# Routed experts in four parts: two banks by two halves of the tokens, in blocks of 32 slots, with fixed weights kept in SBUF

## The chip, the core and the metric

The kernel runs on one core of one Trainium2 chip. A core has a matrix engine (PE, TensorE), a vector engine (DVE), a scalar engine (ACT), GpSimd (POOL) and SyncE (SP), which share an on-chip memory (SBUF) and a matmul accumulator (PSUM). SP, ACT and POOL each have a queue from which DMA transfers are issued. The metric is the device time of one execution in microseconds (us). Everything is float32.

## The reference, cut to what matters

The model embeds image patches and text into 32 x 48 = 1536 tokens of 192 numbers, then applies attention, a routed feed-forward layer, a second attention and a slot layer, each added to its input. The change is mostly in the routed layer, and a little in the attention ahead of it:

```python
w_fk, _ = topk_sparsify(jax.nn.softmax(logits_fk, axis=-1), 4)   # 4 of 128 per token
w_rk, _ = topk_sparsify(jax.nn.softmax(logits_rk, axis=-1), 4)
all_h = jnp.einsum('bsd,ndr->bsnr', x, f_know)       # 128 matrices 192 x 128
h     = jnp.einsum('bsnr,bsn->bsr', all_h, w_fk)
all_out = jnp.einsum('bsr,nrd->bsnd', h, r_know)     # 128 matrices 128 x 192
out     = jnp.einsum('bsnd,bsn->bsd', all_out, w_rk)
```

Only the four chosen experts of a token have a weight other than zero, so each bank (`f_know`, then `r_know`) needs 1536 x 4 token rows, each multiplied by one expert's matrix.

## The kernel before, in words

**Attention** (`attend`) runs over 16 pairs of batch elements. For each pair PE makes two kinds of scores (`scores`), turns the softmax weights of the pair before (`weights_turned`), makes `keys` for the pair after next, multiplies with the values (`values`) and mixes the heads (`mixed`). ACT squares and copies scores out of PSUM (`first_scores`, `grass_scores`), copies the turned weights (`weights_out`) and takes the exponential and the root. DVE prepares masked queries (`query_rows` QX, `grass_rows` GX), the Riemannian term (`riemannian`), the maximum and the normalising. SP clears the four slot tables in DRAM meanwhile.

**Routing** (`route`): the tokens are 12 tiles of 128. PE makes logits for both banks; DVE strikes out the top four in chunks of three tiles (`struck(f, c)`), and `placed(f)` computes for each of a bank's 6144 (token, expert) rows its row in a slot table. It needs matrix products of PE on the way (`counts`: per-expert counts, block starts and ranks). A bank's slot table has `BLOCKS` = 224 blocks of `SLOT` = 64 rows. Block e < 128 belongs to expert e (a *fixed* block, whose weights are known when the kernel is built); blocks 128 to 223 take what is left over (*chosen* blocks, whose expert is a number in `eid` that only the run finds out). After `pos_set[0]` POOL starts to scatter token rows into `x_slots`, one indirect DMA for each tile and choice (`scatter`, 48 in all). `FIRST_TILES` = 7 of the 12 tiles are scattered in this block of the program, the rest in the next.

**The experts** (`routed`): for each of two banks there are 28 groups of four tiles of 128 slot rows, that is eight blocks of 64. A group is loaded (`load_x`, SP), turned by PE into PSUM (`turned`), copied by ACT (`turned_out`), multiplied (`product`, two tiles at a time, each block with its own matrix as the moving operand), copied by DVE (`out_rows`) and stored (ACT). Fixed weights are loaded by SP (`load_static`) into buffers `ws` and, for 12 groups, ahead of time into the space of `got`. Chosen weights are 96 loads of 96 KB for each bank; each needs its expert's number read from SBUF first (`value_load`, a TENSOR_LOAD), and SP and ACT issue half of them each (`load_chosen`), up to `RING` = 8 groups ahead.

The work of the banks is strictly in sequence, through DRAM tables and POOL: 48 scatters into `x_slots`; 28 groups; 48 gathers from `f_slots`; DVE adds four weighted rows for each token (`hf`); 48 scatters into `g_slots`; 28 groups; 48 gathers from `r_slots`; DVE adds them to the residual `h3` and normalises, a quarter of the tokens at a time. Then `slots`, the last stage, begins behind a barrier of all engines.

In the views, `psT` holds turned tiles, `psO` products, `rd_xb` loaded slot rows, `rd_wd` chosen weights, `rd_ws` fixed weights, `rd_got` gathered rows.

## Time and profile before

| | us |
|---|---|
| median of 3 runs (lowest, highest) | 1289.07 (1285.31, 1308.47) |
| the profiled execution, its whole time | 1290.77 |
| the profiled execution, span of the core | 1289.0 |

| engine | busy us (share of the span) | instructions |
|---|---|---|
| PE | 741.2 (57%) | 7013 |
| DVE | 575.4 (45%) | 1482 |
| ACT | 289.1 (22%) | 518 |
| POOL | 239.9 (19%) | 238 |

The span is 1.8 us less than the whole time of the same execution. The DMA engines moved 222.46 MB at a mean of 173 GB/s. "Busy" counts an engine's own instructions; DMA-issuing and register instructions are not in it. The shares are means over stages with different limits, so they say little by themselves: what matters is which wait ends last in each stage, and the rows further down are read for that.

### The profile page before, as it was taken

The page shows a single profiled execution, that of the slowest core. Times are in us where ns is not written, and L with a number is a line of the kernel's source. Part 1 is how long each engine was busy: PE and PEld are TensorE (multiplying, and loading weights), DVE is VectorE, ACT ScalarE, POOL GpSimd, SP SyncE. Part 2 cuts the span into 40 slices and gives each one's busy share as a digit, 9 for nine tenths or more (in the row PEclk, how much of TensorE's full clock was granted, in tenths as well). Part 3 has the DMA queues.
Part 4 walks back from the last instruction along what each step waited for, and adds up shares of the span by engine and source line. Part 5 has one row for each costly group of instructions (what it writes and reads, how often), then busy time and mean ns, then how long its engine had stood idle before and what let it go on. Part 6 is the DMA issues. An engine that isn't in the chain of part 4 may idle for free. (4 is left out here: it accounts for less than half of the span.)

```text
span 1289.0 us, 18368 instructions
## 1 busy us (share of the span) xinstructions
PE 741.2 (57%) x7013; PEld 468.5 (36%) x7013; DVE 575.4 (45%) x1482; ACT 289.1 (22%) x518; POOL 239.9 (19%) x238
## 2 busy tenths in 40 slices
PE   6974993606999967220499800007760049966663
PEld 2433751404777745110266500004440028332232
DVE  6644459985788837882022201102333425321212
ACT  1112333302677633011133200001220014100000
POOL 5002000001111100264100077770007600000000
PEclk9995996956899968665699955558995568988886
DMA  9013030009500003016899931518962259899984
GB/s 303 4 37 81 1 50 0 0 13 373 220 2 2 3 17 111 23 63 214 323 331 312 334 89 51 193 51 311 373 237 74 67 147 415 365 426 428 428 343 89
DMA packets 111189, 222.46 MB, mean 173 GB/s; under 512 B 32064, under 2 KB 78304, under 8 KB 106496
## 3 DMA queue, kind: packets, MB, share of 16 engines
q1 hardware_dynamic: 72768, 176.82, 38.1%
q10 hardware_dynamic: 30400, 28.49, 6.7%
q0 software_dynamic: 7936, 16.00, 4.3%
q8 instruction: 55, 0.90, 0.3%
q14 instruction: 30, 0.25, 0.1%
HBM read 166.87 MB, written 54.39 MB: 172 GB/s over the span
## 5 line engine op out<-in xcount | busy, mean ns | idle before, releaser
L1660 PE MATMUL psT<-keep_ident,rd_xb 128*128 128x128 f32 (+1 forms) x336 | 62.6, 298 | 203.2 <-DMA rd_xb<-g_slots 142.1
L1785 DVE COPY rd_yb<-psO 128x256 f32<-128x256 f32 (+1 forms) x112 | 55.0, 491 | 236.1 <-PE psO L1698 150.7
L1660 PEld LDWEIGHTS psT<-keep_ident,rd_xb 128*128 128x128 f32 (+1 forms) x336 | 35.2, 140 | 229.6 <-DMA rd_xb<-g_slots 144.6
L1728 ACT ACTIVATE rd_xT<-psT 128x256 f32<-128x256 f32 (+1 forms) x104 | 48.5, 481 | 310.6 <-PE psT L1660 286.0
L1603 POOL DMA_INDIRECT rd_got<-f_slots,keep_pos x48 | 47.1, 981 | 139.6 <-DMA f_slots<-rd_yb 125.3
L1603 POOL DMA_INDIRECT rd_got<-r_slots,keep_pos x48 | 50.5, 1053 | 108.4 <-DMA r_slots<-rd_yb 94.1
L1118 POOL DMA_INDIRECT x_slots<-keep_rows_in,keep_pos x48 | 47.5, 989 | 124.4 <-DVE keep_pos L1439 91.1
L913 PE MATMUL psY<-S,mix 128*96 128x288 f32 x192 | 59.0, 464 | 1.6 <-DVE GX L1034 1.6
L2004 PE MATMUL pss<-w_s,hT_s 128*32 128x192 f32 x768 | 43.2, 384 | 22.6 <-DMA w_s<-in_slot_w 22.6
L1118 POOL DMA_INDIRECT g_slots<-hf,keep_pos x48 | 49.3, 1028 | 14.6 <-issue 14.6
L2117 DVE COPY hrow_s<-pss 128x384 f32<-128x384 f32 x32 | 16.4, 553 | 78.8 <-PE pss L1984 78.8
L1698 PE MATMUL psO<-rd_wd,rd_xT 96*64 96x128 f32 (+1 forms) x576 | 49.2, 301 | 0.0
L1715 PE MATMUL psT<-keep_ident,rd_yb 128*96 128x128 f32 x12 | 3.5, 428 | 74.8 <-DVE rd_yb L482 74.8
L2060 ACT ACTIVATE hT_s<-hT_s 128x768 f32<-128x768 f32 x16 | 13.5, 843 | 144.2 <-DVE hT_s L2125 144.2
L1979 PE MATMUL pss<-w_s,xsT_s 128*32 128x384 f32 x128 | 32.0, 579 | 22.7 <-DMA w_s<-in_slot_w 21.6
L896 PE MATMUL psSc<-keep_qkT,QX 96*48 96x48 f32 x768 | 21.4, 214 | 39.8 <-DVE QX L1028 39.8
L868 POOL TENSOR_TENSOR aq<-keep_kn,keep_qn4c 128x576 f32<-128x576 f32 x16 | 18.4, 1149 | 137.2 <-DVE wq L1042 137.2
L913 PEld LDWEIGHTS psY<-S,mix 128*96 128x96 f32 x192 | 34.4, 186 | 23.2 <-issue 7.0
L2004 PEld LDWEIGHTS pss<-w_s,hT_s 128*32 128x32 f32 x768 | 27.5, 127 | 42.0 <-DMA w_s<-in_slot_w 30.7
L246 PE MATMUL psH<-quad,w1g 128*128 128x512 f32 x72 | 35.5, 636 | 4.8 <-DMA side<-in_x_sides 4.8
L661 PE MATMUL psf<-wvT,xst 96*48 96x192 f32 x128 | 24.9, 353 | 21.9 <-ACT xst L701 21.9
L1817 DVE SCALAR_TENSOR_TENSOR keep_oT_all<-rd_got,keep_w,keep_oT_all 128x192 f32<-128x192 f32 x48 | 16.2, 413 | 45.5 <-DMA rd_got<-r_slots,keep_pos 45.5
(354 smaller groups left out, 1634.1 us busy)
## 6 DMA issues: line engine op xcount, KB each, us to landing
w_s<-in_slot_w SPq DMA_DIRECT2D x32, 2304.0 KB, 29.3
x_slots<-zeros SPq DMA_DIRECT2D x12, 896.0 KB, 12.4
rd_xb<-x_slots SPq DMA_DIRECT2D x28, 384.0 KB, 7.3
r_slots<-rd_yb ACTq DMA_DIRECT2D x28, 384.0 KB, 4.9
g_slots<-zeros SPq DMA_DIRECT2D x8, 896.0 KB, 21.1
f_slots<-rd_yb ACTq DMA_DIRECT2D x28, 256.0 KB, 5.8
rd_xb<-g_slots SPq DMA_DIRECT2D x28, 256.0 KB, 5.1
rd_ws<-in_f_static SPq DMA_DIRECT2D x8, 576.0 KB, 9.5
```

The costliest lines, as they stand in the source:

```text
L246: return nc.tensor.matmul(psH[m][:], w1g[:, g, part, 128 * m:128 * m + 128], patches(g, part), start=(g == 0 and part == 0), stop=(g == GC ...
L661: last = nc.tensor.matmul(out, xst[:, u, half, SEQ * bb:SEQ * bb + SEQ], wv_[:, half, :], start=(half == 0), stop=(half == 1))
L896: last = nc.tensor.matmul(psS[64 * half:64 * half + SEQ, kind, bb, SEQ * c:SEQ * c + SEQ], rows[:, half, SEQ * bb + 8 * c:SEQ * bb + 8 * c ...
L913: last = nc.tensor.matmul(Yv[:, bb, :], mix[:, k, :], S[k][:, bb, :], start=(k == 0), stop=(k == 1))
L1118: nc.gpsimd.indirect_dma_start(slots_in, bass.IndirectOffsetOnAxis(pos[:, 2 * i + bank, k:k + 1], 0), rows, None).then_inc(scat, 16)
L1603: nc.gpsimd.indirect_dma_start(got[bank][:, i, k, :], None, SLOTS_OUT[bank], bass.IndirectOffsetOnAxis(pos[:, 2 * i + bank, k:k + 1], 0)). ...
L1660: last = nc.tensor.transpose(psT[n % 4][0:rows, at:at + 128], xb[G % ROWBUFS][:, lo:lo + rows], ident[:])
L1698: last = nc.tensor.matmul(psO[n % 4][SLOT * s:SLOT * s + SLOT, out * j:out * j + out], xT[n % 4][0:hw, at:at + SLOT], ring[0:hw, lo:lo + out],
L1728: last = nc.scalar.activation(xT[n % 4][0:rows[0], 0:2 * each], psT[n % 4][0:rows[0], 0:2 * each], ACT.Copy)
L1785: op.tensor_copy(yb[G % ROWBUFS][:, cols * h:cols * h + cols], psO[n % 4][:, 0:cols]).then_inc(y_sb, 1)
L1979: nc.tensor.matmul(ps[c][at:at + B, 0:SHID // 2], x[:, 0, :], w1[u][:, 3 * i, cols], start=True, stop=False)
L2004: last = nc.tensor.matmul(ps[4][B * e:B * e + B, 0:D], hT[:, c, e, :], w2[u][:, HCH * e + c, :], start=(c == 0), stop=(c == HCH - 1))
```

## The change

`SLOT` goes from 64 to 32 and `BLOCKS` stays 224, now for each *half* of the tokens (tiles 0 to 5, tiles 6 to 11). So there are four parts, in the order bank 0 half 0, bank 0 half 1, bank 1 half 0, bank 1 half 1, each with 14 groups of four tiles, a group being 16 blocks of 32. The slot rows are as many as before. The chosen loads become 96 for each part, 384 in all instead of 192.

- `route` places each half on its own: `placed(u)` for u = 0 to 3, each with its own counts on PE. POOL's first scatter now needs only `struck(0, 0)`, `struck(0, 1)` and `placed(0)`. `FIRST_TILES` is 10. The embedding transpose and ACT's `deviations(1)` move, so that `features(0)` no longer stands behind `deviations(1)`.
- SP loads the fixed weights of the first ten groups already during `route`, the other four at the start of `routed`. They stay for both halves; in part 1 each group's place is reloaded for bank 1 as soon as its product is done.
- `RING` is 3. Of eight chosen loads of a group SP issues five and ACT three.
- POOL's order is gathers and scatters by half; the last two groups of gathers need the DVE to have read the buffer, which holds one half now.
- In `attend`, ACT's square comes before the turned weights' copy and the first scores' copy after it, and DVE makes GX before the Riemannian term.

```diff
-SLOT = 64
+SLOT = 32
 BLOCKS = 224
-FIRST_TILES = 7
+FIRST_TILES = 10
@@ attend, ACT
                 if i + 1 < PAIRS:
-                    first_scores(i + 1)
+                    squared_scores(i + 1)
                 if i:
                     weights_out(i - 1, 1)
                 if i + 1 < PAIRS:
+                    first_scores(i + 1)
                     grass_scores(i + 1)
@@ route, DVE
-            for c in range(CHUNKS):
-                struck(0, c)
+            struck(0, 0)
+            struck(0, 1)
             v.wait_ge(c_in, 4 * 16)
             placed(0)
             owners(0)
-            for c in range(CHUNKS):
-                struck(1, c)
+            struck(0, 2)
+            struck(0, 3)
             owners_out(0)
             placed(1)
             owners(1)
...
@@ routed
-        NG, RING, ROWBUFS, AHEAD = GROUPS_OF_SLOTS, 8, 4, 12
+        NG, RING, ROWBUFS, PARTS = GROUPS_OF_SLOTS, 3, 4, 4
+        ALL = PARTS * NG
...
-                if i % 2 == part:
-                    at = bank * OVERFLOW + place
+                if (i % 8 in (1, 4, 6)) == share:
+                    at = part * OVERFLOW + place
@@ routed, POOL
+            for part in range(PARTS):
+                bank, half = divmod(part, 2)
+                stored(pool, part)
+                for i in range(HT * half, HT * half + HT):
+                    if part and i % TPG == 0:
+                        read = TPG * TOPK * (2 * part - 1 + i // TPG % 2)
+                        if part < 3:
+                            pool.wait_ge(acc, read)
+                        else:
+                            pool.wait_ge(acc3, read - FT * TOPK)
...
@@ routed, SP
+            for G in range(ALL):
+                part, bank, g = where(G)
+                if g + ROWBUFS < NG:
+                    sp.wait_ge(t_ps, 2 * G + 2)
+                    load_x(G + ROWBUFS)
+                sp.wait_ge(y_ps, 2 * G + 2)
+                if part == 1:
+                    load_fixed(sp, FIXED[1], g, fixed(g), fixed_in[g])
+                if G + RING < ALL:
+                    load_chosen(sp, G + RING, 0)
+                if NG <= g + ROWBUFS and G + ROWBUFS < ALL:
+                    load_x(G + ROWBUFS)
@@ routed, PE, product (fixed_feature likewise)
-                        for s in range(2):
+                        for s in range(BPT):
@@ routed, DVE
+            for part in range(PARTS):
+                for n in range(2 * NG):
+                    out_rows(2 * NG * part + n)
+                    if part in (1, 2) and n in (10, 18):
+                        features_joined(2 * (part - 1) + (n == 18))
```

`load_x` waits, at the first group of a part, for the scatters of that half (`scat`). `BPT` is 4, the blocks in a tile.

POOL's whole order from the first scatter to the end of the experts, before:

```order
L1118 DMA x_slots<-keep_rows_in,keep_pos 14336x192 x28
L1495 UNCONDITIONAL_BRANCH
L1594 UNCONDITIONAL_BRANCH
L1118 DMA x_slots<-keep_rows_in,keep_pos 14336x192 x20
L1603 DMA rd_got<-f_slots,keep_pos 128x128 x48
L1118 DMA g_slots<-hf,keep_pos 14336x128 x48
L1603 DMA rd_got<-r_slots,keep_pos 128x192 x48
```

and now:

```order
L1123 DMA x_slots<-keep_oT_all,keep_pos 7168x192 x40
L1524 UNCONDITIONAL_BRANCH
L1636 UNCONDITIONAL_BRANCH
L1123 DMA x_slots<-keep_oT_all,keep_pos 7168x192 x8
L1651 DMA rd_got<-f_slots,keep_pos 128x128 x24
L1123 DMA g_slots<-keep_xT_all,keep_pos 7168x128 x24
L1651 DMA rd_got<-f_slots,keep_pos 128x128 x24
L1123 DMA g_slots<-keep_xT_all,keep_pos 7168x128 x24
L1651 DMA rd_got<-r_slots,keep_pos 128x192 x48
```

The instructions are as many; the gathers and scatters of bank 0's results are cut into halves, and 12 more scatters stand ahead of the branch into `routed`.

SP's queue in bank 0, one group from a load of slot rows to the next, before (`rd_wd` are chosen weights):

```order
L1616 DMA rd_xb<-x_slots 128x768
L1584 TENSOR_LOAD keep_eid
L1585 ISA
L1585 DMA rd_wd<-in_f_know 96x256
L1584 TENSOR_LOAD keep_eid
L1585 ISA
L1585 DMA rd_wd<-in_f_know 96x256
```

and now, in part 1, where the fixed weights of bank 1 come in as well (`keep_fixed`; the slot rows go to `keep_h_all`, the space of the residual):

```order
L1667 DMA keep_h_all<-x_slots 128x768
L1546 DMA keep_fixed<-in_r_static 128x2304
L1621 TENSOR_LOAD keep_eid
L1622 ISA
L1622 DMA rd_wd<-in_f_know 96x256
L1621 TENSOR_LOAD keep_eid
L1622 ISA
L1622 DMA rd_wd<-in_f_know 96x256
L1621 TENSOR_LOAD keep_eid
L1622 ISA
L1622 DMA rd_wd<-in_f_know 96x256
```

The three rows of a chosen load now stand five times in a group (three are shown), where they stood twice.

## Rows read from the trace of the kernel before

**Rows 1.** Busy time by stretch; last columns: granted PE clock, DMA share, GB/s.
```profile
core 0: us, PE busy (x) PEld busy (x) DVE busy (x) ACT busy (x) POOL busy (x), PEclk, DMA share, GB/s
592.00:629.50 37.50, 0.00 (x0) 0.00 (x0) 0.06 (x1) 0.00 (x0) 19.40 (x20) 0.50 1.00 368
629.50:736.00 106.50, 106.43 (x1120) 69.27 (x1120) 23.36 (x55) 33.79 (x64) 0.00 (x0) 0.98 1.00 312
736.00:872.50 136.50, 0.05 (x2) 0.00 (x0) 15.08 (x50) 0.00 (x0) 96.42 (x96) 0.51 0.33 107
872.50:958.00 85.50, 71.13 (x560) 41.63 (x560) 30.68 (x55) 19.96 (x56) 0.00 (x0) 0.94 0.94 332
900.00:930.00 30.00, 23.62 (x189) 13.52 (x186) 10.04 (x19) 6.05 (x17) 0.00 (x0) 0.95 1.05 378
958.00:1049.50 91.50, 6.04 (x24) 4.20 (x24) 29.37 (x109) 5.96 (x17) 50.54 (x48) 0.52 0.29 85
```

**Rows 2.** POOL in order of time: start, length, instruction, idle time before it.
```profile
743.25 0.98 POOL L1603 DMA_INDIRECT rd_got<-f_slots,keep_pos  x1 [125.26 <-DMA f_slots<-rd_yb]
...
804.95 1.01 POOL L1118 DMA_INDIRECT g_slots<-hf,keep_pos  x1 [0.30 <-issue]
...
867.66 0.96 POOL L1118 DMA_INDIRECT g_slots<-hf,keep_pos  x1 [0.30 <-issue]
962.71 0.98 POOL L1603 DMA_INDIRECT rd_got<-r_slots,keep_pos  x1 [94.09 <-DMA r_slots<-rd_yb]
...
1026.61 0.96 POOL L1603 DMA_INDIRECT rd_got<-r_slots,keep_pos  x1 [0.30 <-issue]
```

**Rows 3.** The queues of SP and ACT in order of time.
```profile
707.82 1.11 SPq L1585 DMA_DIRECT2D rd_wd<-in_f_know  x2
708.98 0.45 SPq L1616 DMA_DIRECT2D rd_xb<-x_slots  x1
...
593.08 6.44 ACTq L1585 DMA_DIRECT2D rd_wd<-in_f_know  x8
```

**Rows 4.** DMA issues of the page: count, KB each, median us to landing.
```profile
rd_wd<-in_f_know SPq DMA_DIRECT2D x48, 96.0 KB, 5.2
g_slots<-hf,keep_pos POOLq DMA_INDIRECT x48, 2.2
```

**Rows 5.** PE in order of time: bank 0, bank 1, then the last stage.
```profile
702.60 1.09 PE L1698 MATMUL psO<-rd_wd,rd_xT 96*64 96x128 f32 x16
...
704.19 1.54 PE L1670 MATMUL psO<-rd_got,rd_xT 128*64 128x128 f32 x16
705.66 0.66 PE L1660 MATMUL psT<-keep_ident,rd_xb 128*128 128x128 f32 x4
...
945.95 0.87 PE L1698 MATMUL psO<-rd_wd,rd_xT 128*64 128x192 f32 x8
...
1106.14 2.16 PE L2004 MATMUL pss<-w_s,hT_s 128*32 128x192 f32 x48
```

**Rows 6.** Attention, one pair, all engines in order of time.
```profile
444.02 0.64 ACT L992 ACTIVATE pT<-psX 48x576 f32<-48x576 f32 x1
...
444.70 1.53 PE L936 MATMUL psX<-pT,keep_v_all 48*32 48x96 f32 x24 [0.59 <-ACT pT L992]
444.78 1.35 DVE L1034 TENSOR_TENSOR GX<-psY,mask 96x1152 f32<-96x1152 f32 x1
...
446.19 3.15 PE L913 MATMUL psY<-S,mix 128*96 128x288 f32 x12
```

**Rows 7.** Routing: PE, then DVE, in order of time.
```profile
498.55 5.27 PE L1208 MATMUL psr<-keep_xT,Wf 96*128 96x384 f32 x8 [4.95 <-ACT keep_xT L1301]
...
519.06 1.75 DVE L1405 SCALAR_TENSOR_TENSOR mark<-hot,first 128x1536 f32<-128x1536 f32 x1
...
524.87 0.29 DVE L1414 SCALAR_TENSOR_TENSOR start<-psr,beyond 128x128 f32<-128x128 f32 x1 [2.98 <-PE psr L1242]
...
592.21 0.06 DVE L1787 MEMSET rd_eps<- 128x1 f32 x1 [3.88 <-PEq L452]
```

More of the change, by code:

```diff
@@ new lines, in struck, with placed @@
+                    n = i - HT * half
+                    ch.then(op.tensor_tensor(cum[f][:, half, n + 1], cum[f][:, half, n], hot[f][:, i], ALU.add))
+            def placed(u):
+                f, half = divmod(u, 2)
+                mine = slice(HT * half, HT * half + HT)
+                op.memset(junk[:, 0:1], 0.0).then_inc(cums[u], 1)
+                wide = first[:].unsqueeze(1).to_broadcast([128, HT, NEUR])
+                ch.mark(op.scalar_tensor_tensor(out=place[f][:, mine, :], in0=hot[f][:, mine, :], scalar=CHOSEN, in1=wide,
+                                                op0=ALU.mult, op1=ALU.add))
+                v.wait_ge(c_ps[u], 1)
+                ch.then(op.tensor_scalar(cnt[u][:], ps[5][:, 0:1], float(SLOT - 1), None, ALU.add))
+                ch.then(op.tensor_copy(cnti[u][:, 0:1], cnt[u][:]))
+                ch.then(op.tensor_scalar(cnti[u][:, 1:2], cnti[u][:, 0:1], SLOT.bit_length() - 1, None, ALU.arith_shift_right))
+                ch.then(op.tensor_copy(nbf[u][:], cnti[u][:, 1:2]))
+                ch.then(op.tensor_scalar(nbf[u][:], nbf[u][:], -1.0, 0.0, ALU.add, ALU.max))
+                op.tensor_copy(nbw[u][:], nbf[u][:].to_broadcast([128, NEUR])).then_inc(nb[u], 1)
+                v.wait_ge(st_ps[u], 1)
+                ch.then(op.scalar_tensor_tensor(out=start[u][:], in0=ps[4][:, 0:NEUR], scalar=float(SLOT),
@@ L1422, in placed @@
                                                     op0=ALU.is_ge, op1=ALU.mult))
-                    last = op.tensor_tensor(three, three, rank, ALU.add)
-                    last.then_inc(r_sb[f], 1)
-                    v.wait_ge(r_sb[f], c + 1)
-                    ch.then(op.tensor_tensor(three, three, more, ALU.add))
+                    op.tensor_tensor(three, three, rank, ALU.add).then_inc(r_sb[u], 1)
+                    v.wait_ge(r_sb[u], n + 1)
+                    ch.wait()
+                    ch.then(op.tensor_tensor(three, three, ranked[:], ALU.add))
@@ L1489, in _ @@
             owners(1)
+            struck(1, 0)
+            struck(1, 1)
+            owners_out(1)
+            placed(2)
+            owners(2)
+            struck(1, 2)
+            struck(1, 3)
             numbered(0)
+            owners_out(2)
+            placed(3)
+            owners(3)
             numbered(1)
-            owners_out(1)
+            owners_out(3)
             weighted(0)
@@ L1651, in turned @@
                 G, h = divmod(n, 2)
-                bank, g = divmod(G, NG)
+                part, bank, g = where(G)
                 if h == 0:
@@ L1675, in product @@
                 G, h = divmod(n, 2)
-                bank, g = divmod(G, NG)
-                hw, parts, out = HW[bank], PARTS[bank], W_OUT[bank]
-                static, chosen = slot_blocks(g)
-                buf, loaded, before, _ = home(G)
-                weights = {(j, s): (buf, i) for i, (j, s, _) in enumerate(static)}
+                part, bank, g = where(G)
+                hw, pieces, out = HW[bank], PIECES[bank], W_OUT[bank]
+                own, chosen = slot_blocks(g)
+                weights = {(j, s): (fixed(g), i) for i, (j, s, _) in enumerate(own)}
                 weights |= {(j, s): (wd[G % RING], i) for i, (j, s, _) in enumerate(chosen)}
                 if h == 0:
-                    pe.wait_ge(loaded, 16 * (before + 1))
+                    pe.wait_ge(fixed_in[g], 16 * (bank + 1))
                 else:
@@ L1722, in turned_out @@
                 G, h = divmod(n, 2)
-                bank, g = divmod(G, NG)
-                each = PARTS[bank] * 128
+                part, bank, g = where(G)
+                each = PIECES[bank] * 128
                 rows = [columns(bank, g, 2 * h + j)[0][1] for j in range(2)]
@@ L1749, in _ @@
                 load_chosen(act, G, 1)
-            for bank in range(2):
-                for G in range(bank * NG, (bank + 1) * NG):
-                    turned_out(2 * G)
-                    turned_out(2 * G + 1)
-                    if G % NG:
-                        after(G - 1)
-                after((bank + 1) * NG - 1)
+            for G in range(ALL):
+                if G and G % NG == 0:
+                    after(G - 1)
+                turned_out(2 * G)
+                turned_out(2 * G + 1)
+                if G % NG:
+                    after(G - 1)
+            after(ALL - 1)
             def unit_rows_out(g):
@@ L1779, in out_rows @@
                 G, h = divmod(n, 2)
-                bank = G // NG
+                bank = where(G)[1]
                 cols = 2 * W_OUT[bank]
@@ L2167, in build @@
         gathered = [ctx.enter_context(nc.semaphore(f"gathered{g}")) for g in range(2)]
[L2168 removed]
+        scat = [[ctx.enter_context(nc.semaphore(f"scattered{bank}_{half}")) for half in range(2)] for bank in range(2)]
+        fixed_in = [ctx.enter_context(nc.semaphore(f"fixed_in{g}")) for g in range(GROUPS_OF_SLOTS)]
         gath = [[ctx.enter_context(nc.semaphore(f"routed_in{bank}_{g}")) for g in range(4)] for bank in range(2)]
```

374 lines of the change are left out of this document (180 added, 194 removed).

## The prediction

> **What bounds it now.** I read the stretches first, since the change rewrites one third of the program and leaves the rest. The experts run from 592 us to 1049.5 us. In that time PE works in two stretches only, 629.5 to 736 (bank 0) and 872.5 to 958 (bank 1); between them and behind them it does nothing, 136.5 us and 91.5 us long, and the reader is to see POOL's busy time there: 96.4 us and 50.5 us [rows 1]. POOL in order of time shows why: 48 gathers from 743.25 to 804.95, 48 scatters to 868.6, later 48 gathers from 962.71 to 1027.6 [rows 2]. Each is one issue of about 1 us and a gap of 0.3 us, back to back, so a gather costs 61.7/48 = 1.29 us, a scatter 63.7/48 = 1.33 us, a gather of the wider rows 64.9/48 = 1.35 us. POOL's issue rate, not the DMA engines (share 0.33 and 0.29), sets these stretches. In front of bank 0 it is the DMA engines instead: share 1.00 at 368 GB/s for 37.5 us, while 9.2 MB of fixed weights and 48 chosen loads come in ahead of the slot rows [rows 1]. In bank 0 PE is busy 106.4 of 106.5 us, 3.8 us a group; in bank 1 71.1/28 = 2.5 us a group out of 3.05, with the DMA share at 0.94 [rows 1].
>
> So the chain is: weights by DMA, PE, POOL, DMA and PE mixed, POOL.
>
> **The change, part by part.**
>
> *PE's own work.* There are twice as many block products, each with half the columns of the array. A product of two chosen tiles in bank 0 is 16 records (8 matmuls, the records come in twos) in about 1.02 us, from one start to the next; two fixed tiles take 1.47 us, one half-group of turns 0.59 us [rows 5]. The stationary operand is 64 wide there, so two blocks share the array. The nearest row for 32 wide is in the last stage: 48 records (24 matmuls) of 192 columns in about 2.1 us, that is four matmuls in 0.35 us, where bank 1 now spends 0.8 us on four of 64 wide, 0.40 us a pair [rows 5]. Four share the array where two did, so a tile's time stays or falls a little. I take PE unchanged: 4.0 us for a group with three fixed tiles, 3.8 us otherwise in bank 0, 2.5 us in bank 1. Bounds: nothing, and a doubling of the products if four don't overlap at 128 columns.
>
> *SP's issue.* Two chosen loads take 1.11 us from the first issue to the end of the second, of which a last issue is 0.32 us, so one costs 0.79 us of queue, with its TENSOR_LOAD; a load of slot rows costs 0.45 us [rows 3]. Five and one: 4.4 to 4.45 us a group (three and one for the first four groups of a part: 2.8 us). This is above PE's 3.8 us and well above 2.5 us: **SP becomes the bound of parts 0, 2 and 3.** ACT has three at 0.87 us (8 in 6.44 us) [rows 3], a store and two copies, 0.36 + 1.2 us: 4.1 us, just under. Part 0 is 4 x 4.0 + 10 x 4.45 = 60.5 us (before, half of bank 0: 53 us).
>
> *DMA in part 1.* Slot rows in and out are 14 x 0.655 MB, chosen weights 96 x 0.098 MB, fixed weights of bank 1 12.6 MB, POOL's gathers and scatters of half 0 3.1 MB, `h3` 1.2 MB: 35.5 MB. The rates seen under load are 312 GB/s (bank 0, PE as bound, so a lower bound), 378 GB/s (900 to 930) and 368 GB/s (592 to 629.5) [rows 1]. That gives 114 us, 94 us and 96 us. SP is also held for some us at the tenth group, waiting for the first scatters into `g_slots`. I take 100 us, near the two rows with the engines full. *A page's limit beside it:* the Trainium skill (DMA: Bandwidth & Descriptors, Specifications) gives about 358 GB/s for HBM per core; by it the part is 99 us. The row of 378 GB/s is above that limit, so the rows decide.
>
> *POOL's transfers.* Those of half 0 in bank 0 (24 gathers, 24 scatters) lie beside part 1, whose 100 us cover 7.2 + 30.9 + 31.8 + 2.2 = 72 us. The 7.2 us are from the last product (736.05) to the first gather, which waits for the store [rows 1, 2], the 2.2 us the landing [rows 4]. Those of half 1 lie beside part 2, which takes SP 4 x 2.8 + 10 x 4.45 = 56 us: cover is 16 us short, so **part 3 starts on POOL's clock, not SP's**: 72 us after part 1 ends. Part 3 is then 56 us of SP's issue and 6 us for the last chosen load (5.2 us to landing [rows 4]) and its product. The gathers of bank 1's half 0 lie beside part 3. Only 24 are left behind it: 4.7 us for the store, 32.4 us. DVE's join of half 0 goes beside them. From the last gather to the next stage it was 1049.7 - 1027.6 = 22.1 us, and stays.
>
> *The start.* DVE sets the end of `route` (592.2) [rows 7]. `features(0)` waited 4.95 us for ACT [rows 7]; with `deviations(1)` behind it, -5 us. `placed` was 17.3 us a bank: 5.8 us to `start` [rows 7], four chunks, a tail. For a half I count 3.8 us to `start` (half the multiply, half the PE wait of 2.98 us), two chunks of 2.4 us, a tail and `owners`: 10.9 us, four times, 43.5 against 35.5, and two more `owners_out` of 0.5 us: +9 us. POOL's 40 scatters (51 us) start at about 510 and are done before that end. Behind it SP issues nine chosen loads (7.1 us), 3.1 MB of fixed weights (8.5 us at 368 GB/s) and the first slot rows (2.4 us): PE starts 18 us after the barrier instead of 37.3 us. Bounds: 13 us (4.7 MB at 368 GB/s) and 37 us.
>
> *Attention.* PE waits 0.59 us a pair for ACT's copy of the turned weights, and the mixing starts just when GX is done (446.13) [rows 6]. One ACT step ahead of that copy goes (0.53 us), GX comes 1.2 us earlier. So 0.53 us x 14 pairs = -7.5 us; bounds 0 and 0.59 x 16 = 9.4 us. A further gain is excluded: PE has no other idle time in the pair.
>
> **The sum**, in the profile's own time (span 1289.0): barrier 592.2 - 7.5 - 5 + 9 = 588.7; PE starts 606.7; part 0 ends 667.2; part 1 767.2; half 1 scattered 767.2 + 72.1 = 839.3; part 3 ends 839.3 + 56 + 6 = 901.3; gathers end 938.4; next stage 960.5, where it was 1049.7. That is -89.2 us, a span of 1199.8; the profiled run was 1290.8 in all, 1.7 us above the median shown, so against the median 1289.07 - 89.2 = **1200 us**.
>
> **The rivals.**
> 1. *Less than I take.* Part 0 runs at PE's pace (55 us), part 1 at 378 GB/s or above (94 us or less), the start at its lower bound (-5 us): -17 us, about 1182. For it: 428 GB/s does not occur in the experts, but 378 does; against it: SP's 0.79 us is very regular.
> 2. *The queues are slower than 4.45 us.* A ring of three leaves a chosen load 3P - 1.1 us (P the group's time) for SP's 4 us and the landing. At 5.2 us [rows 4] it fits (12.2 against 9.2). If ACT's or SP's issues stretch to 5.5 us a group, parts 0 and 3 take 10 x 1.05 us more each: about 1221.
> 3. *Four blocks don't overlap.* Products double: bank 0 6.3 us a group, part 0 +27 us, part 1 88 us and still under DMA's 100, bank 1 3.9 us and under SP's 4.45: about 1227. Against: the row of 24 matmuls in 2.1 us.
> 4. *PE's clock falls.* Between the banks the granted clock is 0.51 of full speed (1.2 of 2.4 GHz), and it is 0.98 where PE has no gaps [rows 1]; with gaps of 0.6 us in three it was 0.94. If gaps of 40% in part 1 bring 1.2 GHz throughout, bank 0 is 7.8 us a group, 109 us for part 0 and for part 1, part 3 +4: about 1262, the same within 2%.
> 5. *The other side: the short ring starves PE.* Before, eight groups were ahead, now three, and the chosen loads stand on SP's queue behind slot rows and fixed weights. Time per group is then (4 + 1.1 + landing)/3. At a landing of 18 us parts 0 and 3 lose all 89 us (7.7 us a group); from 21 us on the kernel is over 2% slower, about 1318. For it: fixed weights issued into a full queue do land late; against: 5.2 us is the median with the engines at 1.00 [rows 1, 4].
>
> **Chances.** Forecast 0.55, rival 1 0.13, rival 2 0.13, rival 3 0.06, rival 4 0.07, rival 5 0.06. A measurement of this kernel tells about 2% (26 us) from no change: faster is below 1263. Faster 0.87, same 0.07, slower 0.06. The forecast's own terms span 114 and 94 us in part 1, and 13 to 25 us at the start; with rivals 1 to 3 that is 1172 to 1240.
>
> **What would show it.** SP's queue without gaps at 4.4 us a group in part 0, PE waiting for `rd_wd`; part 1 near 100 us at a DMA share of 1 and a rate of 350 to 380 GB/s; a hole on PE of some 15 us ahead of part 3, ended by the load behind the last `g_slots` scatter; 24 gathers alone at the end; the attention's pair at 8.9 us instead of 9.46. It is wrong if part 1 shows under 320 GB/s, if PE's products of four blocks take over 0.5 us a set, or if the first group waits over 25 us.

## The result and the profile after

The changed kernel takes 1219.32 us (median of 4 runs, 1209.93 to 1231.56) where the kernel before took 1292.74 us on the same chip; the ratio is 0.943, 95% interval 0.932 to 0.953. It was run again with later experiments: 1218.09 us, ratio 0.948 (0.936 to 0.960). The forecast was 1200 us with a range of 1172 to 1240: the sign and the range hold, the number is 19 us too low.

First the stretches of the experts in the profiled execution (span 1220.6 us), against [rows 1]. Columns as there: busy us of each engine, PE's granted clock, the DMA engines' share and rate.

```profile
core 0: us, PE busy (x) PEld busy (x) DVE busy (x) ACT busy (x) POOL busy (x), PEclk, DMA share, GB/s
604.50:671.00 66.50, 57.56 (x1014) 33.86 (x1014) 11.47 (x28) 16.75 (x32) 0.00 (x0) 0.90 0.88 264
671.00:686.00 15.00, 13.10 (x244) 7.14 (x243) 2.94 (x7) 4.88 (x12) 6.65 (x7) 1.00 0.97 296
686.00:708.00 22.00, 7.03 (x96) 3.65 (x92) 1.27 (x3) 1.79 (x3) 16.32 (x18) 0.66 1.08 319
708.00:725.00 17.00, 11.12 (x144) 6.42 (x144) 4.64 (x16) 2.38 (x4) 6.22 (x7) 0.70 1.06 288
725.00:784.50 59.50, 39.80 (x535) 22.79 (x536) 8.89 (x26) 7.73 (x13) 17.07 (x18) 0.70 1.06 307
784.50:861.00 76.50, 45.25 (x506) 21.45 (x506) 23.86 (x54) 10.08 (x28) 47.53 (x48) 0.75 0.90 298
861.00:928.00 67.00, 45.22 (x502) 21.17 (x500) 15.35 (x28) 10.28 (x28) 22.99 (x24) 0.73 0.93 300
928.00:987.00 59.00, 6.14 (x28) 4.20 (x24) 29.10 (x109) 5.96 (x17) 26.38 (x24) 0.50 0.30 87
```

Part 0 is the first row, part 1 the next four, then parts 2 and 3 and the tail. The 136.5 us between the banks, in which PE had nothing to do, are gone: POOL's busy time now stands in rows in which PE works too. What is not there is a rate above 320 GB/s: the DMA engines are busy 0.97 to 1.08 of part 1 and move 288 to 319 GB/s, where bank 1 before had 332 and, in one stretch, 378.

What PE waited for from 600 to 960 us (in all, times, longest):

```profile
PE psT L1709 <- DMA keep_h_all<-x_slots: 44.6, 2, 40.8
PE psO L1748 <- DMA rd_wd<-in_f_know: 41.9, 14, 8.7
...
PE psO L1748 <- DMA rd_wd<-in_r_know: 23.4, 15, 3.1
PE psO L1748 <- ACT rd_xT L1776: 18.4, 13, 4.3
```

The first is mostly the start. Behind it stand the chosen weights, 65 us over both banks. Before, PE did not wait for them in its first 55 us of bank 0 at all (630 to 685.5 us; the last number is PE's idle time ahead of these products):

```profile
L1698 PE MATMUL psO<-rd_wd,rd_xT 96*64 96x128 f32 x160 | 11.8, 281 | 0.0
```

POOL, SP's queue and PE at the seams between the parts (start, length, instruction, idle time before it and what ended it):

```profile
677.53 0.98 POOL L1651 DMA_INDIRECT rd_got<-f_slots,keep_pos  x1 [82.22 <-DMA f_slots<-rd_yb]
716.95 1.01 POOL L1123 DMA_INDIRECT g_slots<-keep_xT_all,keep_pos  x1 [9.45 <-DVE keep_xT_all L1843]
752.30 0.97 POOL L1123 DMA_INDIRECT g_slots<-keep_xT_all,keep_pos  x1 [20.32 <-DVE keep_xT_all L1843]
792.67 0.98 POOL L1651 DMA_INDIRECT rd_got<-f_slots,keep_pos  x1 [25.39 <-DMA f_slots<-rd_yb]
```
```profile
855.85 0.33 SPq L1667 DMA_DIRECT2D keep_h_all<-g_slots  x1
```
```profile
858.55 0.69 PE L1709 MATMUL psT<-keep_ident,keep_h_all 128*128 128x128 f32 x2 [8.93 <-DMA keep_h_all<-g_slots]
```

The gathers of half 1 begin 8.2 us after part 1's end at 784.5. The last scatter ends at 854.5; SP issues part 3's first slot rows at 855.85, and PE, which stood 8.93 us for them, goes on at 858.55. That is the forecast hole, at the forecast place, with 9 us instead of 16.

### The profile page after: what moved, and what is told of

It reads as the page before. It is cut to its first block and busy times, and to the rows that moved or that the text cites. A ratio compares the mean times of both kernels' runs of the same rounds, so it can differ in the third digit from the quotient of the medians.

```text
span 1220.6 us, 21887 instructions
## 1 busy us (share of the span) xinstructions
PE 781.0 (64%) x8377; PEld 474.0 (39%) x8377; DVE 582.4 (48%) x1522; ACT 289.5 (24%) x518; POOL 236.3 (19%) x238
## 5 line engine op out<-in xcount | busy, mean ns | idle before, releaser
L1709 PE MATMUL psT<-keep_ident,keep_h_all 128*128 128x128 f32 (+1 forms) x336 | 74.0, 339 | 56.3 <-DMA keep_h_all<-x_slots 44.6
L1748 PE MATMUL psO<-rd_wd,rd_xT 96*32 96x128 f32 (+1 forms) x1152 | 63.8, 364 | 65.3 <-DMA rd_wd<-in_f_know 41.9
L1709 PEld LDWEIGHTS psT<-keep_ident,keep_h_all 128*128 128x128 f32 (+1 forms) x336 | 40.6, 158 | 95.7 <-DMA keep_h_all<-x_slots 45.5
L1123 POOL DMA_INDIRECT x_slots<-keep_oT_all,keep_pos x48 | 47.7, 994 | 114.0 <-DVE keep_pos L1458 72.5
L1748 PEld LDWEIGHTS psO<-rd_wd,rd_xT 96*32 96x32 f32 (+1 forms) x1152 | 37.2, 133 | 83.1 <-DMA rd_wd<-in_f_know 46.1
L1123 POOL DMA_INDIRECT g_slots<-keep_xT_all,keep_pos x48 | 46.7, 974 | 43.8 <-DVE keep_xT_all L1843 29.8
L2057 PE MATMUL pss<-w_s,hT_s 128*32 128x192 f32 x768 | 40.8, 369 | 22.1 <-DMA w_s<-in_slot_w 22.1
L914 PE MATMUL psY<-S,mix 128*96 128x288 f32 x192 | 52.9, 427 | 0.6 <-DVE GX L1039 0.4
L2032 PE MATMUL pss<-w_s,xsT_s 128*32 128x384 f32 x128 | 31.5, 571 | 24.8 <-DMA w_s<-in_slot_w 23.7
L2113 ACT ACTIVATE hT_s<-hT_s 128x768 f32<-128x768 f32 x16 | 13.5, 842 | 140.7 <-DVE hT_s L2178 140.7
L1721 PE MATMUL psO<-keep_fixed,rd_xT 128*32 128x128 f32 (+1 forms) x768 | 40.6, 311 | 5.2 <-ACT rd_xT L1776 2.5
L914 PEld LDWEIGHTS psY<-S,mix 128*96 128x96 f32 x192 | 31.1, 169 | 19.3 <-issue 6.2
L1748 PE MATMUL psO<-keep_fixed,rd_xT 128*32 128x192 f32 x384 | 29.2, 429 | 14.4 <-ACT rd_xT L1776 14.4
```

What stands on the lines that cost most here:

```text
L914: last = nc.tensor.matmul(Yv[:, bb, :], mix[:, k, :], S[k][:, bb, :], start=(k == 0), stop=(k == 1))
L1123: nc.gpsimd.indirect_dma_start(slots_in, bass.IndirectOffsetOnAxis(pos[:, 2 * i + bank, k:k + 1], 0), rows, None).then_inc(scat, 16)
L1709: last = nc.tensor.transpose(psT[n % 4][0:rows, at:at + 128], xb[G % ROWBUFS][:, lo:lo + rows], ident[:])
L1721: last = nc.tensor.matmul(out[SLOT * s:SLOT * s + SLOT], x[lo:hi, at:at + SLOT], buf[lo:hi, w:w + RANK], start=(i == 0), stop=(i == 1))
L1748: last = nc.tensor.matmul(psO[n % 4][SLOT * s:SLOT * s + SLOT, out * j:out * j + out], xT[n % 4][0:hw, at:at + SLOT], ring[0:hw, lo:lo + out],
L2032: nc.tensor.matmul(ps[c][at:at + B, 0:SHID // 2], x[:, 0, :], w1[u][:, 3 * i, cols], start=True, stop=False)
```

## The experiments

Lengths of parts come from one profiled execution each. Two executions of the changed kernel itself differ little but in part 1: 66.6, 113.5, 76.2 and 67.4 us, and 67.7, 106.1, 76.0 and 67.6 us. A difference of under 8 us in part 1 is no evidence. A part's rate times its length gives its bytes.

**Does the gain come from the overlap?** POOL's transfers of bank 0 wait until part 1 is stored, DVE's joins come behind part 1, and part 2 waits for both halves:

```diff
-                stored(pool, part)
+                stored(pool, max(part, 1))
@@ SP, load_x of part 2
                     sp.wait_ge(scat[bank][part % 2], 16 * HT * TOPK)
+                    if part == 2:
+                        sp.wait_ge(scat[1][1], 16 * HT * TOPK)
@@ PE
-                if n + 1 < 2 * ALL:
+                if n + 1 < 2 * ALL and n + 1 != 4 * NG:
                     turned(n + 1)
                 product(n)
+                if n + 1 == 4 * NG:
+                    turned(n + 1)
@@ DVE
-                    if part in (1, 2) and n in (10, 18):
-                        features_joined(2 * (part - 1) + (n == 18))
                 if part == 1:
+                    for g in range(GATHERS):
+                        features_joined(g)
```

> The changed kernel with the overlap of bank 0's results undone: POOL's 48 gathers and 48 scatters start only when part 1 is stored, DVE joins all four quarters behind part 1, and part 2 waits for both halves' scatters (PE turns part 2's first group only behind part 1's last product). Theory: the hiding is the gain. Part 2 starts 7 + 62 + 64 + 5 = 138 us behind part 1 instead of 3 us; parts 1 and 2, without POOL's traffic and its waits beside them, get 5 to 20 us shorter in all: 1219 + 120 = about 1339. Rival: POOL's transfers take nearly as much from the parts they lie beside as they hide, then the parts shrink by 40 us or more and the time is under 1315.

Measured: 1335.6 us, ratio 1.035 (1.031 to 1.040). Without the overlap the change is a loss of 46 us, with it a gain of 73: the hiding is the gain, and the rival, under 1315 us, is out. Part 1 shows a second thing:

```profile
669.00:772.50 103.50, 65.95 (x1004) 37.66 (x1004) 12.00 (x29) 16.67 (x32) 0.00 (x0) 0.79 1.01 286
772.50:845.00 72.50, 0.00 (x0) 0.00 (x0) 6.47 (x25) 0.00 (x0) 52.86 (x55) 0.50 0.17 53
```

With no transfer of POOL's beside it (POOL 0.00), part 1 still takes 103.5 us at a share of 1.01 and only 286 GB/s. So POOL's small rows are not what keeps the rate low.

**What holds part 1?** Bank 1's fixed blocks keep bank 0's weights, so 12.6 MB are not loaded (the fixed products of bank 1 are then not the reference's):

```diff
-                if part == 1:
-                    load_fixed(sp, FIXED[1], g, fixed(g), fixed_in[g])
@@ PE
-            pe.wait_ge(fixed_in[g], 16 * (bank + 1))
+            pe.wait_ge(fixed_in[g], 16)
```

> Bank 1's fixed blocks are multiplied with bank 0's weights, so the 12.6 MB of part 1 are not loaded and its fixed products are not the reference's. Theory D: part 1 has then 22.9 MB, 74 us at the 307 GB/s that it showed, but SP's issue holds it at 4 x 2.8 + 10 x 5 = 61 us, so about 74 to 78 us; POOL's chain of half 0 (72 us) fits beside it; the whole falls by 30 to 38 us, to 1182 to 1190 us. If part 1 is set by something else (POOL's chain and the joins on DVE that stand in its order, 103 us in the run without POOL's transfers), it stays at 95 us or more and the whole above 1200 us.

Measured: 1184.4 us, ratio 0.920 (0.915 to 0.925); part 1 is 77.7 us.

```profile
668.60:746.30 77.70, 59.45 (x1007) 34.28 (x1008) 17.57 (x52) 16.56 (x32) 46.99 (x48) 0.87 0.98 293
```

With a third of its bytes gone, part 1 is 28 to 36 us shorter, and the rate is 293 GB/s where it was 305 and 317. So part 1 is set mostly by its bytes, with POOL's chain inside it. But bytes are not all of it: two runs further down both move 31.2 MB in part 1 instead of 34.6; the one with the late reload takes 99.6 us, the one with fewer bytes in each chosen load 110.2 us, at a share of 1.00 and 284 GB/s. Over all traces part 1 runs at 284 to 324 GB/s; what sets the rate within that range is not shown. (Of the whole's 34 us some are the routing's: the barrier of this profile is at 579.7 us, not 585.)

**What holds parts 0, 2 and 3: SP's queue or the DMA engines?** Five kernels. In what was expected before the runs, Q is the theory that SP's queue with its issue time sets their pace, D that the 16 DMA engines do, R that a ring of three groups is too short for the landing time. Constant expert numbers, on SP and on ACT, so that no TENSOR_LOAD stands ahead of a chosen load (the chosen products are not the reference's):

```diff
-                    e = eng.value_load(eid[0:1, at:at + 1])
                     eng.dma_start(wd[G % RING][0:HW[bank], each * i:each * i + each],
-                                  CHOSEN[bank][bass.ds(e, 1)].rearrange("e p n -> p (e n)")).then_inc(wd_ld[G % RING], 16)
+                                  CHOSEN[bank][at % NEUR:at % NEUR + 1].rearrange("e p n -> p (e n)")).then_inc(wd_ld[G % RING], 16)
```

> The changed kernel, but each chosen load takes an expert whose number is fixed in the program, so its TENSOR_LOAD is gone; the bytes and the number of loads stay (other experts' weights are used, so the result is another). Theory Q (SP's queue bounds parts 0, 2 and 3): a chosen load falls from 0.8-0.9 us of SP's queue to about 0.4 us, five a group, and parts 0, 2 and 3 go from 66, 76 and 67 us to the next limit, 58 to 62 us: 20 to 30 us less in all, about 1193. Theory D (the DMA engines bound all four parts, at about 300 GB/s): the parts stay, less than 8 us in all, 1211 or more.

Measured: 1200.0 us, ratio 0.929 (0.923 to 0.935). Part 0 66.4 us (unchanged), part 2 75.6, part 3 58.3 instead of 67.5. The rows are parts 0 to 3:

```profile
598.80:665.20 66.40, 58.27 (x1013) 34.51 (x1014) 11.47 (x27) 16.90 (x32) 0.00 (x0) 0.89 0.97 264
665.20:772.30 107.10, 70.31 (x1007) 39.38 (x1008) 17.83 (x53) 16.78 (x32) 46.27 (x48) 0.72 1.03 316
772.30:847.90 75.60, 44.84 (x505) 21.36 (x505) 23.62 (x54) 10.09 (x28) 46.30 (x48) 0.70 0.91 311
847.90:906.20 58.30, 41.74 (x502) 19.98 (x502) 15.62 (x29) 10.53 (x28) 23.00 (x24) 0.79 1.00 337
```

In part 0 nothing was gained, though SP now stood 24.8 us waiting for PE's products. In part 3 9 us were gained: PE waits 5.4 us less (for chosen weights 13.9 us instead of 16.1, for ACT's copies 2.4 instead of 5.6), and is busy for 41.7 us instead of 45.2, at a granted clock of 0.79 instead of 0.73. Part 2 is tied to POOL, PE's wait ahead of part 3 grew to 10.7 us. Of the whole's 19 us some 5 lie ahead of the experts, whose barrier is at 579.5 us here.

The edit takes the TENSOR_LOADs from both queues, so its time alone doesn't say which queue was late. The order of issue and use does. In part 0 of the changed kernel, one group's five chosen loads on SP and the product that uses them, the last of the five issued at 644.85:

```profile
640.87 4.30 SPq L1622 DMA_DIRECT2D rd_wd<-in_f_know  x5
648.87 1.08 PE L1748 MATMUL psO<-rd_wd,rd_xT 96*32 96x128 f32 x32 [1.32 <-DMA rd_wd<-in_f_know]
```

With constants the last of five is issued at 636.25:

```profile
634.49 2.22 SPq L1621 DMA_DIRECT2D rd_wd<-in_f_know  x5
648.40 1.08 PE L1747 MATMUL psO<-rd_wd,rd_xT 96*32 96x128 f32 x32 [2.45 <-DMA rd_wd<-in_f_know]
```

In the changed kernel SP issued its last load only 4.0 us ahead of the product that waited for it. Over all such waits of part 0 it is 2.9 to 5.3 us, where ACT issued its last 9.0 to 12.7 us ahead; in part 3 it is 2.8 to 5.6 us and 7.9 to 11.3. So SP's queue was late and ACT's was not. With constants SP issued 12.2 us ahead and PE waited all the same (8.2 to 12.9 us over part 0's waits, 7.6 to 11.6 in part 3): now the transfers themselves are late. The share in part 0 rose from 0.88 to 0.97 at the same 264 GB/s, in part 3 from 0.93 to 1.00 at 337 instead of 300 GB/s.

Fewer bytes: a chosen load brings 64 rows of its 96 or 128, the rest of the buffer is zero (again not the reference's products; the instructions that zero it are left out here):

```diff
-                    eng.dma_start(wd[G % RING][0:HW[bank], each * i:each * i + each],
-                                  CHOSEN[bank][bass.ds(e, 1)].rearrange("e p n -> p (e n)")).then_inc(wd_ld[G % RING], 16)
+                    eng.dma_start(wd[G % RING][0:64, each * i:each * i + each],
+                                  CHOSEN[bank][bass.ds(e, 1)][:, 0:64].rearrange("e p n -> p (e n)")).then_inc(wd_ld[G % RING], 16)
```

> The changed kernel, but each chosen load brings only 64 of its 96 (bank 0) or 128 (bank 1) rows, the rest of the buffer being zero; TENSOR_LOADs, loads and row sizes stay as they are (a third and a half of the chosen weights are left out). 3.1 MB less in each part of bank 0, 4.7 MB less in each of bank 1. Theory D: at about 300 GB/s 10 us less in parts 0 and 1, up to 15 us less in parts 2 and 3, in all 35 to 50 us: about 1177. Theory Q: parts 0, 2 and 3 stay, only part 1 gets 10 us shorter: about 1209.

Measured: 1232.5 us, ratio 0.956 (0.950 to 0.962): 13 to 14 us more than the changed kernel, with fewer bytes. Neither theory expected that, nor that part 1 would not get shorter.

```profile
604.40:681.40 77.00, 60.50 (x1013) 35.21 (x1014) 11.46 (x27) 16.55 (x32) 0.00 (x0) 0.88 0.64 193
868.80:942.20 73.40, 49.20 (x502) 22.28 (x502) 15.63 (x29) 10.19 (x28) 22.97 (x24) 0.66 0.71 216
```

The DMA engines have time (0.64, 0.71), yet parts 0 and 3 grow by 10 and 6 us. In part 0 the issue of a chosen load on SP takes 0.51 us in the mean instead of 0.37, and that of a load of slot rows, which the edit leaves alone, 0.72 instead of 0.43, so that SP's busy time rises by 9.8 us (51.3 to 61.1), about as part 0 does. SP's last chosen load now comes 2.1 to 3.8 us ahead of the product that waits for it. So the edit did not do only what it was made for: it made the queue slower as well. Why the issues take longer is open.

Both edits at once:

> Both edits at once: the expert's number is a constant of the program (no TENSOR_LOAD) and a chosen load brings 64 of the 96 or 128 rows of its matrix (the rest of the buffer is zero), so the chosen products are not the reference's. SP has then 5 x 0.52 + 0.45 = 3.1 us to issue in a group, below PE's 3.8 to 4.0 us, and a group of part 0 moves 18% fewer bytes (8 x 32 KB of 1.44 MB). Theory D (with constants the 16 DMA engines bound part 0 at 66.4 us): part 0 comes down to PE's own pace, 55 to 58 us, part 3 to under 55 us, the whole to 1180 to 1190 us. Theory R (the ring of three is too short for the landing time, whatever the bytes): part 0 stays above 62 us, the whole near 1200 us. Theory Q alone (only the queue's issue time counts) would have brought part 0 to PE's pace with constants already, which it did not; it expects here the same as with constants, 66 us.

Measured: 1195.2 us, ratio 0.931 (0.917 to 0.944).

```profile
606.50:668.10 61.60, 55.20 (x1013) 33.10 (x1014) 11.46 (x27) 16.78 (x32) 0.00 (x0) 0.94 0.90 240
839.90:894.90 55.00, 40.99 (x502) 19.89 (x502) 15.62 (x28) 10.51 (x28) 23.00 (x24) 0.80 0.96 277
```

Part 0 comes down only now, to 61.6 us; 3.1 of these 4.8 us are PE's busy time (55.2 us instead of 58.3, at a clock of 0.94 instead of 0.89). That lies between what theories D and R gave (55 to 58, over 62), so this run alone doesn't tell them apart. The longer ring does:

```diff
-        NG, RING, ROWBUFS, PARTS = GROUPS_OF_SLOTS, 3, 4, 4
+        NG, RING, ROWBUFS, PARTS = GROUPS_OF_SLOTS, 4, 4, 4
```

> RING is 4 instead of 3, nothing else. Theory Q and theory D (SP's issue or the DMA engines set the pace of parts 0, 2 and 3): nothing changes but a few us, 1213 to 1222 us; part 0 within 2 us of 66.6. Theory R (a chosen load does not land in time in a ring of three): the time per group falls by up to a quarter, part 0 to 58 us or less, part 3 to 60 us, the whole to about 1200 us. If the ring also smooths part 1, where PE waited 8.7 us for one load behind fixed weights, 3 to 6 us more.

> Constant expert numbers (no TENSOR_LOAD; the chosen products are not the reference's) with RING 4 instead of 3. With constants alone part 0 took 66.4 us and part 3 58.3 us, though SP had time to spare. Theory D (the DMA engines set the pace there): a longer ring changes nothing, part 0 65 to 68 us, part 3 57 to 60 us, the whole within 4 us of 1200. Theory R (with the queue out of the way, the ring of three is the next limit): part 0 58 us or less, part 3 52 us, the whole about 1188 us.

Measured: 1217.3 us with the ring alone, ratio 0.948 (0.939 to 0.956), parts 67.3, 110.5, 75.7 and 65.1 us; with constants 1207.6 us, ratio 0.940 (0.935 to 0.944), parts 67.7, 105.2, 75.8 and 57.5 us. The ring alone is no gain that can be told; with constants the whole is 7.6 us above the run with the short ring, outside the 4 us that D allowed, but the parts are within 2 us. Its experts start at 604.7 us where the other's started at 598.8, ahead of any ring. What PE waited for in part 0 is the evidence, first of the changed kernel, then of the ring of four alone, then of constants with it:

```profile
PE psO L1748 <- DMA rd_wd<-in_f_know: 8.1, 5, 3.3
```
```profile
PE psT L1709 <- DMA keep_h_all<-x_slots: 51.0, 6, 43.6
```
```profile
PE psT L1708 <- DMA keep_h_all<-x_slots: 47.6, 7, 41.3
```

The waits for chosen weights, 8.1 us (7.9 with constants and the short ring), are gone with four groups ahead, and waits for slot rows stand in their place: 7.4 us (51.0 less the first, 43.6) and 6.3 us (47.6 less 41.3). The wait moved from one load to the other and the part kept its length, so the lead of one kind of load is not the limit; R is out. Which limit it is differs between the two runs. A load of slot rows and the turn that waits for it, first with the ring alone, then with constants as well:

```profile
639.76 0.42 SPq L1667 DMA_DIRECT2D keep_h_all<-x_slots  x1
645.52 1.11 PE L1709 MATMUL psT<-keep_ident,keep_h_all 128*128 128x128 f32 x4 [2.19 <-DMA keep_h_all<-x_slots]
```
```profile
643.27 0.43 SPq L1666 DMA_DIRECT2D keep_h_all<-x_slots  x1
657.64 0.66 PE L1708 MATMUL psT<-keep_ident,keep_h_all 128*128 128x128 f32 x4 [1.15 <-DMA keep_h_all<-x_slots]
```

With real expert numbers SP issues the slot rows 5.8 us ahead of their turn, behind its chosen loads; with constants 14.4 us ahead, and they still land late. So part 0 has two limits within 2 us of each other: with its 51 us of busy time SP's queue, and with 16 us less of it the transfers. Not all of it is waiting: PE itself is busy 57.6 of the 66.5 us, at a clock of 0.90. And the second limit is not a fixed rate: here it stands at 264 GB/s, and the run further down that loads slot rows first moves 310 GB/s in part 0. Why the transfers take so long at 264 is not shown.

**The attention.** `attend` as it was before, everything else as changed (in this run `first_scores` does both steps again; which of the two orders, ACT's or DVE's, gives what was not tested):

```diff
                 if i + 1 < PAIRS:
-                    squared_scores(i + 1)
+                    first_scores(i + 1)
                 if i:
                     weights_out(i - 1, 1)
                 if i + 1 < PAIRS:
-                    first_scores(i + 1)
                     grass_scores(i + 1)
@@ DVE
+                if i + 1 < PAIRS:
+                    riemannian(i + 1)
...
-                if i + 1 < PAIRS:
-                    riemannian(i + 1)
```

> The changed kernel with the attention's order of before (ACT's first scores ahead of the turned weights, DVE's GX behind the Riemannian term). The prediction's step says 0.53 us a pair, 7.5 us more: about 1227. Rival: the reordering gives nothing because PE is busy anyway: 1219.

Measured: 1231.7 us, ratio 0.955 (0.950 to 0.960); the barrier is at 599.0 us instead of 584.8, twice what was forecast for this edit. A mixing at half clock, early in the attention of the kernel before, then one at full clock in the changed one:

```profile
317.11 5.84 PE L913 MATMUL psY<-S,mix 128*96 128x288 f32 x12 [1.64 <-DVE GX L1034]
```
```profile
432.43 3.15 PE L914 MATMUL psY<-S,mix 128*96 128x288 f32 x12
```

And the stretch of the attention of before, then of after:

```profile
307.00:345.00 38.00, 34.21 (x492) 25.07 (x490) 25.22 (x44) 20.62 (x28) 3.45 (x3) 0.84 0.86 356
345.00:460.00 115.00, 107.20 (x1775) 82.51 (x1770) 95.67 (x176) 79.71 (x107) 12.64 (x11) 0.97 0.01 2
```
```profile
306.00:345.00 39.00, 37.31 (x585) 28.07 (x582) 31.28 (x52) 26.43 (x35) 4.60 (x4) 0.94 0.85 351
345.00:444.00 99.00, 97.71 (x1670) 76.01 (x1669) 90.34 (x168) 73.82 (x99) 11.50 (x10) 1.00 0.01 2
```

From the third step on, the step from one mixing to the next is 8.91 us for every pair. Before it was 9.46 us for most and 12.15, 11.15 and 11.14 us for three; the mixing of 3.15 us took 5.84, 4.84 and 4.83 us in those, and 4.84 us in the last pair. The granted clock rose from 0.84 to 0.94 and from 0.97 to 1.00. The fifteen steps take 148.3 us before and 135.2 now; with the last mixing it is 153.2 - 138.3 = 14.8 us. Of these 0.55 us a pair, 8.2 us, are waits, and the rest, 6.6 us, is the clock: before, where PE had short waits in each pair, it fell to 1.2 GHz four times between 315 and 460 us; now PE has next to none (busy 97.7 of 99 us) and it stays at 2.4 GHz from 311 to 447 us. With the old order in the changed kernel the slow steps are back: 12.38, 11.15, 10.95 and 10.96 us, the others, but for the first, at 9.46 us.

**The start, and a version that beats both.** SP issues chosen loads and slot rows in turn at the start of `routed`, the four late fixed loads behind them:

```diff
-            for G in range(RING):
-                load_chosen(sp, G, 0)
+            for G in range(ROWBUFS):
+                if G < RING:
+                    load_chosen(sp, G, 0)
+                load_x(G)
             for g in range(FIXED_AHEAD, NG):
                 load_fixed(sp, FIXED[0], g, fixed(g), fixed_in[g])
-            for u in range(ROWBUFS):
-                load_x(u)
```

> At the start of the experts SP issues chosen loads of a group and its slot rows in turn, and the four fixed loads that come late (3.1 MB) behind them, instead of nine chosen loads, four fixed loads and then slot rows. If the 19.6 us between the barrier and PE's first turn are SP's issue and the 3.1 MB in front of the slot rows, PE starts 8 to 12 us earlier, at 592 to 596 us. What is gained is kept at the end of part 0 only as far as part 0 is bound by SP's issue alone (8 us: 1211 us); if the DMA engines bound the start and part 0 together, the bytes are only moved behind and part 0 gets longer by the same: 1217 to 1220 us.

Measured: 1208.5 us (1202.8 to 1216.0), ratio 0.940 (0.930 to 0.949), beside 1218.1 us (1211.8 to 1223.7) of the changed kernel on the same chip. The medians are 9.6 us apart, but the ranges and intervals overlap, so the size is not settled. PE starts at 593.2 us instead of 605.0, and part 0 takes 71.2 us instead of 67.7:

```profile
593.20:664.40 71.20, 59.56 (x1013) 34.53 (x1014) 11.47 (x27) 16.78 (x32) 2.03 (x3) 0.87 1.05 310
```

Of 12 us, 8 stay at the end of part 0; the 3.1 MB now lie in it, at a share of 1.05. In the profiled executions only 3 us are left of them at the end, since part 1 took 113.1 us here and 106.1 there, which is within its scatter.

On top of it, the reload for bank 1 comes `LAG` = 4 groups later, its last four groups (3.1 MB) in part 2:

```diff
-                if part == 1:
-                    load_fixed(sp, FIXED[1], g, fixed(g), fixed_in[g])
+                late = G - NG - LAG
+                if 0 <= late < NG:
+                    load_fixed(sp, FIXED[1], late, fixed(late), fixed_in[late])
```

> Two edits over the changed kernel: slot rows first at the start (as in the run before, 1208.5 us), and the fixed weights of bank 1 are reloaded four groups later (the last four of the 14, 3.1 MB, in part 2 instead of part 1). Theory D (part 1 is set by its bytes at some 310 GB/s, part 2 by POOL's 71 us and a queue that has 6 us to spare): part 1 falls by 3.1 MB / 0.31 = 10 us, from 113 or 106 to about 100 us, part 2 grows by 0 to 6 us, the whole 1200 us. If part 2's pace is set by the same DMA engines, the bytes only move: part 2 grows by 8 to 10 us and the whole stays at 1207 to 1210 us.

Measured: 1201.35 us (1197.16 to 1202.78), ratio 0.932 (0.928 to 0.936), below every run of the changed kernel. Parts 1 and 2:

```profile
664.20:763.80 99.60, 68.12 (x1007) 38.45 (x1008) 17.69 (x52) 16.66 (x32) 46.30 (x48) 0.75 1.03 313
763.80:839.00 75.20, 48.21 (x505) 22.18 (x506) 23.77 (x54) 10.30 (x28) 47.16 (x48) 0.66 1.00 345
```

Part 1 is 13.5 us shorter than with the first edit alone (6.5 us shorter than the shorter of the changed kernel's own two, so this length by itself proves nothing), part 2 0.8 us longer, at 345 GB/s instead of 305: it had room because it waits for POOL anyway. Part 3 is 3.4 us longer (68.8 us). The whole is 17 us under the changed kernel and 7 us under the first edit alone. These runs were on another chip: by ratios to the kernel before, 0.932 (0.928 to 0.936) stands just clear of the changed kernel's second measurement, 0.948 (0.936 to 0.960), but not of the first edit's 0.940 (0.930 to 0.949), so what the late reload adds is not settled.

## Why the prediction was right, and where it was not

In order of its sum, forecast and then found (profile's time):

- **Barrier** 588.7, found 584.8. Attention was the mis-sized term: -7.5 us forecast, -14.8 found from the first mixing to the end of the last. The step "a further gain is excluded: PE has no other idle time in the pair" failed, since it looked at idle time in one pair of [rows 6], and that pair was at full clock. Behind the attention the route costs 8.6 us more than before where -5 + 9 = 4 was forecast.
- **PE's start** 18 us after the barrier, found 19.6. Right. A change of SP's order there shows that slot rows stood behind 3.1 MB and nine chosen loads, as said.
- **PE's own work unchanged.** Right at full clock, against [rows 5]: a product of two chosen tiles of bank 0 is still 1.08 us, of two fixed ones 1.49, with twice the records. Rival 3 is out.

```profile
640.87 1.49 PE L1721 MATMUL psO<-keep_fixed,rd_xT 128*32 128x128 f32 x32
642.29 0.66 PE L1709 MATMUL psT<-keep_ident,keep_h_all 128*128 128x128 f32 x4
643.41 1.08 PE L1748 MATMUL psO<-rd_wd,rd_xT 96*32 96x128 f32 x32 [0.47 <-DMA rd_wd<-in_f_know]
```

- **SP's issue bounds parts 0, 2 and 3, 4.45 us a group.** Half right. SP's queue is the first limit in parts 0 and 3. The transfers are the next: in part 0 nothing lies between the two, in part 3 9 us. The size was low: the same five loads now take 4.30 us of queue and slot rows up to 0.61, against 0.79 and 0.45 us [rows 3].

```profile
639.93 0.42 SPq L1667 DMA_DIRECT2D keep_h_all<-x_slots  x1
...
645.22 0.61 SPq L1667 DMA_DIRECT2D keep_h_all<-x_slots  x1
```

  From 639.93 to 645.22 one group is 5.3 us, of which 0.5 us lies between the slot rows' load and the first chosen one. In part 3 a TENSOR_LOAD takes 0.45 us in the mean, in part 0 0.35. Part 0 took 66.6 us instead of 60.5, which is rival 2 at over half its price.
- **Part 1, 100 us from 35.5 MB.** The largest miss, 13.5 us in this execution and 6 in the other. The bytes are nearly right (34.6 MB). The rate was taken near 368 and 378 GB/s, and the row that was nearest, bank 0 of before with 312 GB/s at a share of 1.00 [rows 1], was put aside as "PE as bound, so a lower bound". A share of 1.00 said otherwise: there the DMA engines were full as well, with the same kinds of loads. By that row part 1 is 114 us, and it took 113.5 and 106.1. The sentence "it is wrong if part 1 shows under 320 GB/s" came true. The rule of the Trainium skill (DMA: Bandwidth & Descriptors, Specifications) of about 358 GB/s for HBM did not help to choose: no row of part 1 reaches it, and in the kernel before two rows, 368 and 378 GB/s, lie above it.
- **Part 3 starts on POOL's clock.** Right: 72.1 us from part 1's end to the landing of the last scatter forecast, 71.4 found (784.5 to SP's issue behind it at 855.85). The hole is 8.9 us and not 16, since part 2 was slower by itself. There PE waited longer for ACT's copies, which stand behind ACT's own issues, than for chosen weights (from 784 to 861 us):

```profile
PE psO L1748 <- ACT rd_xT L1776: 12.8, 7, 4.3
...
PE psO L1748 <- DMA rd_wd<-in_r_know: 7.3, 6, 2.0
```

  ACT was to be "just under" SP; in part 2 that is the part of the step that failed, and it costs nothing only because POOL ends later. In the run with constants and fewer bytes the hole is 14 us, in the one without the reload 3.4.
- **Part 3 itself: 62 us from that landing to its end**, found 72.3 (855.85 to 928.1), which is rival 2 at its full price. SP's last chosen load goes out at 924.3, 68 us after the first slot rows where 56 were forecast, and 3.8 us before the end where 6 were.
- **24 gathers alone at the end.** Right: 38.6 us from part 3's end to the last gather against 37.1, then 20.6 us against 22.1.
- **The rest** lost 6.1 us behind the experts (233.2 us against 239.3), which no step said; it is 232 to 237 us in the other kernels, so most of it is scatter; that the one trace of before lies above all others is not explained.

Terms: -3.9 + 1.6 + 6.1 + 13.5 - 0.7 + 10.2 + 0 - 6.1 = 20.7, and 1220.6 - 1199.8 = 20.8. The experts alone took 31 us more than forecast. That the number is only 19 us off owes something to luck: 13 us of that came back from the attention's clock and from the last stage, for reasons that the forecast did not have. Of rival 4 (PE's clock) a part is true: the granted clock is 0.66 to 0.75 from 686 us to the end of part 3. It stands in a sum with the waits (the constants gave back 3.5 us of PE's busy time in part 3 beside 5.4 us of waits), and what it costs by itself was not tested. Rival 5 is out: one group of part 1 did wait 8.7 us for chosen weights, with fixed loads of 1.15 MB issued ahead of them, but with a ring of four the whole keeps its time.

## What to carry to other kernels

Where a stage stands at a DMA share of 1.00, its rate is the rate to plan with for the same kinds of loads, even if PE is busy as well, with a margin: part 1 ran at 284 to 324 GB/s in eleven kernels. A better rate seen elsewhere has to be earned by other transfers. A wait that shrinks with a longer ring is only gained if no other wait grows: look at what each transfer's waits add up to. How long ahead of its use a late load was issued tells the queue from the transfers: 4 us ahead it was the queue, 12 us ahead the transfers. The kernel that moved bytes out of the stage that they bound, into one that waits for another engine, was the fastest that still does all the work (1201 us), though what that move gave by itself is not settled; a deeper ring gained nothing that can be told.
